# Dense chunks consumed two steps into the next round, and a residual added by the storing DMA, in a graph layer on one core

## The edit

The number of dense chunks goes from 50 to 51, that of gathered ones from 565 to 564. The dense chunk is taken at place 2 (`TURN`) of the round after the one whose steps carry its bursts. In place of the three plain rounds there are 14 gathered chunks ahead of the first super-round (`PRE`), and the last ten of these carry the bursts of the first dense chunk; the last chunk of all is dense. The psum banks of the bursts are five entries over three banks. The key row is loaded in two parts. The columns of `lanes` lie by feature and then by lane, so that `pick` reads and reduces contiguous elements. `move` becomes a tensor_tensor. The residual is stored to `out` in the first stage, and the last stage adds to it with an accumulating DMA from GpSimd's queue; `q` is loaded block by block into five tiles that are free then, four of them among the 14 chunks. The updates go in units of ten nodes over two banks, three units deep, in place of units of four over one bank, five deep. The shift by the bias is VectorE's for all blocks.

```diff
-UNIT = 4
-UNITS = 5
+UNIT = 10
+UNITS = 2
+UPDS = 3
-        ps_dense = [bank(4), bank(7)]
-        ps_upd = [bank(2 + u) for u in range(UNITS)]
+        ps_dense = [bank(4), bank(7), bank(4), bank(7), bank(2)]
+        ps_upd = [bank(2 + 2 * u, 2) for u in range(UPDS)]
 # sync
-                sp.dma_start(r_dram[lo:hi, :], xr[lo:hi, :]).then_inc(r_stored, 16)
+                sp.dma_start(out_v[lo:hi, :], xr[lo:hi, :]).then_inc(r_stored, 16)
...
-            sp.wait_ge(burst_done, STEPS * S + 1)
-            sp.wait_ge(lane_hot_ready, STEPS * S + 1)
-            sp.wait_ge(dense_ready, T * S + 1)
-            for lo, hi in parts:
-                sp.dma_start(hq[lo:hi, :], q_dram[lo:hi, :]).then_inc(reloaded, 16)
-                sp.dma_start(xr[lo:hi, :], r_dram[lo:hi, :]).then_inc(reloaded, 16)
+            for j in range(PRE):
+                n = SLOTS * RAW + j
+                refill(n, ring(n), PRE0 + j)
...
+                if j % 2 == 0 and j // 2 < FB - 1:
+                    load_q(j // 2, q_back)
...
+            sp.wait_ge(burst_done, STEPS * DENSE)
+            load_q(FB - 1, last_q_back)
 # gpsimd
-            with pool.Fori(0, ROUNDS) as i:
+            with pool.Fori(0, MAINS // SLOTS) as i:
                 for k in range(SLOTS):
+                    gather(i * SLOTS + k, k)
+            for k in range(MAINS % SLOTS):
+                gather(MAINS - MAINS % SLOTS + k, k)
...
-            for i in range(FB - 2):
-                shift(i)
-            for i in range(FB - 1):
-                residual(i)
+            pool.wait_ge(r_stored, 32)
+            for i in range(FB):
+                pool.wait_ge(gelu_ready, i + 1)
+                nc.gpsimd.dma_start(out_v[:, final_cols(i)], y_blk[i], accum_op=ALU.add).then_inc(out_stored, 16)
+            pool.wait_ge(out_stored, 16 * FB)
 # vector
             def move(rel_c, w):
                 dve.wait_ge(hot_ready, w + 1)
-                nc.vector.tensor_scalar(rel_c, rel_c, -float(W), None, ALU.add).then_inc(rel_moved, 1)
+                nc.vector.tensor_tensor(rel_c, rel_c, width[:].broadcast_to([P, T]), ALU.subtract).then_inc(rel_moved, 1)
...
-                picked_v = picked.rearrange("p (a h) -> p a h", a=G)
+                picked_v = picked.rearrange("p (h a) -> p h a", a=G)
                 nc.vector.tensor_tensor(
-                    picked_v, ps_dense[t % 2][:, 0:G * H].rearrange("p (a h) -> p a h", a=G),
-                    mask[:, t, :].rearrange("p (a h) -> p a h", h=1).broadcast_to([P, G, H]),
+                    picked_v, ps_dense[t][:, 0:G * H].rearrange("p (h a) -> p h a", a=G),
+                    mask[:, t, :].rearrange("p (h a) -> p h a", h=1).broadcast_to([P, H, G]),
                     ALU.mult).then_inc(picked_ready, 1)
...
+                for p in range(SUPER):
+                    c, d = super_chunk(s, p), step_at(p)
                     first, base, end = end, next_base, load_end(c)
                     rel_c = rel[:, bass.ds(c * T, T)]
                     one_hot(rel_c)
+                    if d is None:
+                        make_mask(s + 1)
+                    elif d < STEPS - 1:
+                        lane_one_hot(s + 1, d + 1)
+                    elif not last:
+                        shift_key(s + 2, 0)
+                        lane_one_hot(s + 2, 0)
+                    if d == 0:
+                        pick(s, T - 1)
+                    elif d is not None and d % 2 == 0:
+                        pick(s + 1, d // 2 - 1)
+                    if d == 3:
+                        shift_key(s + 1, 1)
+                    if p + 1 == TURN:
+                        dense_argument(s, c + 1, super_place(TURN))
...
 # tensor
+                    if d is not None:
+                        burst(s + 1, d)
+                    windows(super_place(p), super_chunk(s, p), first, end)
...
+    dense = 51
```

More of the change, by code:

```diff
@@ L58, in gnn_layer @@
     STEPS = 2 * SLOTS
[L59 to L62, removed]
+    SUPER = STEPS + 1
+    DENSE = SIDES - RAW
+    S = DENSE - 1
+    PRE0 = MIX * RAW
+    PRE = MAINS - SLOTS * RAW - STEPS * S
+    SUPER0 = PRE0 + PRE
+    MAIN0 = SLOTS * RAW + PRE
+    FINAL = NCH - 1
     LANE = A1 * G
@@ L286, in mixed_chunk, with super_chunk, super_main, ring @@
             return i * MIX + k
[L288 to L292, removed]
+        def super_chunk(s, p):
+            return s * SUPER + SUPER0 + p
+        def super_main(s, d):
+            return s * STEPS + MAIN0 + d
+        def ring(n):
+            return n % SLOTS
+        def step_at(p):
+            return None if p == TURN else p - (p > TURN)
+        def super_place(p):
+            return 2 if p == SUPER - 1 else p % 2
+        def wait_for(engine, semaphore, value):
+            if not isinstance(value, int) or value > 0:
+                engine.wait_ge(semaphore, value)
+        KEY_PARTS = [(0, (T - 1) * P), ((T - 1) * P, T * P)]
         def place(k):
@@ L373, in mixed_round @@
                     load_stage(2 * i + 2, build)
-                refill(mixed_chunk(i, SLOTS), SLOTS, STEPS + 1 if last else MIX)
+                refill_side(i, mixed_chunk(i, SLOTS))
             sp.wait_ge(pad_zero, 1)
@@ L390, in _ @@
             sp.wait_ge(lane_ready, BUILDS + 1)
-            load_key(step_chunk(0, STEPS))
+            for part in range(2):
+                load_key(0, part)
             with sp.Fori(BUILDS + 1, RAW - 1) as i:
@@ L394, in _, with super_round @@
             mixed_round(RAW - 1, last=True)
[L396 to L401, removed]
-            sp.wait_ge(burst_done, STEPS * S + 1)
-            sp.wait_ge(lane_hot_ready, STEPS * S + 1)
-            sp.wait_ge(dense_ready, T * S + 1)
-            for lo, hi in parts:
-                sp.dma_start(hq[lo:hi, :], q_dram[lo:hi, :]).then_inc(reloaded, 16)
-                sp.dma_start(xr[lo:hi, :], r_dram[lo:hi, :]).then_inc(reloaded, 16)
[L409 to L421, removed]
+            sp.wait_ge(raw_turned, RAW)
+            for j in range(PRE):
+                n = SLOTS * RAW + j
+                refill(n, ring(n), PRE0 + j)
+                if j >= PRE - STEPS:
+                    next_key(0, j - (PRE - STEPS))
+                if j % 2 == 0 and j // 2 < FB - 1:
+                    load_q(j // 2, q_back)
+            def super_round(s, last=False):
+                for p in range(SUPER):
+                    d = step_at(p)
+                    if d is None:
+                        refill_side(s + RAW, super_chunk(s, p))
+                        continue
+                    if not last or d < SLOTS:
+                        refill(super_main(s, d), ring(MAIN0 + d), super_chunk(s, p))
+                    if not last:
+                        next_key(s + 1, d)
+            with sp.Fori(0, S - 1) as s:
+                super_round(s)
+            super_round(S - 1, last=True)
+            sp.wait_ge(burst_done, STEPS * DENSE)
+            load_q(FB - 1, last_q_back)
         @block.gpsimd
@@ L458, in _ @@
             pool.wait_ge(table_stored, 16 * 2 * NB)
-            with pool.Fori(0, ROUNDS) as i:
-                for k in range(SLOTS):
[L462 to L468, removed]
@@ L485, in _, with gather @@
-            for i in range(FB - 2):
-                shift(i)
-            for i in range(FB - 1):
-                residual(i)
+            def gather(n, k):
+                pool.wait_ge(idx_ready, n + 1)
+                pool.nop(nofuse=True)
+                for t in range(T):
+                    nc.gpsimd.indirect_dma_start(
+                        out=rows[:, k, t * H:(t + 1) * H], out_offset=None, in_=table[0:N, :],
+                        in_offset=bass.IndirectOffsetOnAxis(ap=idx[:, k, t:t + 1], axis=0),
+                    ).then_inc(rows_landed[k], 16)
@@ L548, in _, with message @@
             nc.scalar.copy(w_agg[:], ps_wagg[0:H + 1, 0:H]).then_inc(wagg_copied, 1)
[L550 to L554, removed]
+            act.wait_ge(consts, 9)
+            def message(n, k, c, at):
+                act.wait_ge(z_ready, n + 1)
+                nc.scalar.activation(msg[:, at, :, 0:H], rows[:, k, :].rearrange("p (t h) -> p t h", h=H),
@@ L591, in _, with super_round @@
                 mixed_round(i)
[L593 to L609 removed]
+            for j in range(PRE):
+                n = SLOTS * RAW + j
+                message(n, ring(n), PRE0 + j, j % 2)
+            def super_round(s):
+                for p in range(SUPER):
+                    d = step_at(p)
+                    if d is None:
+                        dense_message(s, super_place(p))
+                    else:
+                        message(super_main(s, d), ring(MAIN0 + d), super_chunk(s, p), super_place(p))
+            with act.Fori(0, S) as s:
+                super_round(s)
+            dense_message(S, 0)
+            def gelu(i):
+                act.wait_ge(shifted, i + 1)
+                nc.scalar.activation(y_blk[i], y_blk[i], ACT.Gelu_apprx_tanh).then_inc(gelu_ready, 1)
```

(147 more changed lines are left out.)

286 lines of the change are left out of this document (127 added, 159 removed).

## The program it belongs to

```python
h = jnp.maximum(_layernorm(x), 0.0)                       # eps 1e-5
msg = jnp.concatenate([h[src], edge_attr], axis=-1)
msg = jax.nn.gelu(msg @ W1 + b1) @ W2 + b2
agg = segment_sum(msg, dst, 12500)
y = jnp.concatenate([h, agg], axis=-1) @ W3 + b3
y = (y - mean(y)) * rsqrt(var(y) + 1e-6) * ln_scale + ln_bias
out = x + (jax.nn.gelu(y) + h)
```

## Baseline

| | |
|---|---|
| time, median of 3 runs | 3819.84 us (3818.52 to 3821.63) |
| the profiled execution | 3818.97 us, span 3817.2 us |
| PE busy (TensorE matmul) | 3221.1 us, 84% |
| POOL busy (GpSimd) | 2875.3 us, 75% |
| DVE busy (VectorE) | 1817.9 us, 48% |
| ACT busy (ScalarE) | 486.6 us, 13% |
| chain that ended last, by engine | POOL 40%, PE 25%, issue 18%, DVE 6%, DMA 5% |
| granted TensorE clock, 1000 to 3500 us | 0.95 |
| granted TensorE clock, 3640 to 3740 us and from there to the end | 0.54 and 0.50 |

### Profiler output for the unedited kernel

One profiled execution on the slowest core, in us unless ns is written; L12 is line 12 of the kernel. 1 busy time (PEld: TensorE's weight loads), 2 busy tenths in 40 slices (PEclk: granted clock), 3 DMA queues, 4 the chain that ended last, 5 costly groups with the idle time before them and its releaser, 6 DMA issues.

```text
span 3817.2 us, 66793 instructions
## 1 busy us (share of the span) xinstructions
PE 3221.1 (84%) x17506; PEld 1745.2 (46%) x17807; DVE 1817.9 (48%) x3794; ACT 486.6 (13%) x1288; POOL 2875.3 (75%) x2901
## 2 busy tenths in 40 slices
PE   2665798989989898989898989898998989898945
PEld 2444454444444444444444444444444444444425
DVE  5432454454444445444444444544444454444425
ACT  3321111111111111111111111111111111111112
POOL 7777777777777777777777777777777777777763
PEclk8555899999999999999999999999999999999965
DMA  7222111111111111111111111111111111111151
GB/s 206 71 67 57 41 36 40 37 40 36 40 36 39 38 36 40 36 40 36 40 36 40 37 40 36 40 36 40 36 40 36 36 40 36 40 36 40 36 100 39
DMA packets 170273, 174.89 MB, mean 46 GB/s; under 512 B 59368, under 2 KB 109576, under 8 KB 169374
## 3 DMA queue, kind: packets, MB, share of 16 engines
q0 software_dynamic: 92000, 94.39, 13.0%
q1 hardware_dynamic: 78005, 78.24, 7.6%
HBM read 156.18 MB, written 16.21 MB: 45 GB/s over the span
## 4 chain that ended last, share of the span: by engine, by line
POOL 40%; PE 25%; issue 18%; DVE 6%; DMA 5%; DVEq 2%; ACT 2%; POOLq 1%; SPq 0%; ACTq 0%
POOL rows L465 40%; PE psum L743 17%; DMA rows<-table,idx 4%; PE psum L724 4%; PE psum L688 3%; DVEq L955 2%; DVE rows L1024 1%; PE psum L803 1%; DVE region L993 1%; DVE region L1017 1%; DVE rows L931 1%; ACT msg L554 1%; DVE rows L1030 1%; ACT msg L597 1%; DMA raw<-in_x,src_all 0%
## 5 line engine op out<-in xcount | busy, mean ns | idle before, releaser
L465 POOL DMA_INDIRECT rows<-table,idx x2825 | 2795.4, 990 | 868.7 <-issue 844.3
L743 PE MATMUL psum<-region 128*128 128x512 bf16 x9450 | 2238.3, 392 | 102.2 <-DVE region L993 82.5
L743 PEld LDWEIGHTS psum<-region 128*128 128x128 bf16 x9750 | 969.1, 101 | 1379.0 <-issue 310.2
L724 PE MATMUL psum<-hot,msg 128*65 128x64 f32 x6250 | 521.3, 236 | 338.4 <-ACT msg L597 183.4
L724 PEld LDWEIGHTS psum<-hot,msg 128*65 128x65 f32 x6250 | 499.1, 150 | 511.0 <-DVE hot L935 408.1
L931 DVE TENSOR_TENSOR rows<-rows,psum 128x320 f32<-128x320 f32 x565 | 273.7, 484 | 756.3 <-DMA rows<-table,idx 752.6
L935 DVE TENSOR_TENSOR hot<-dst_all,iota 128x320 f32<-128x320 f32 x625 | 308.4, 493 | 674.4 <-issue 674.4
L554 ACT ACTIVATE msg<-rows 128x320 f32<-128x320 f32 x565 | 266.1, 471 | 2688.5 <-DVE rows L931 2688.4
L688 PE MATMUL psum<-w_edge,edge 81*128 81x320 f32 x1130 | 495.5, 524 | 44.0 <-issue 30.6
L993 DVE TENSOR_TENSOR region<-region,lane_key 128x896 bf16<-128x896 int32 x501 | 510.9, 1020 | 1.2
L949 DVE TENSOR_TENSOR sums_all<-sums_all,psum 65x64 f32 x625 | 134.4, 215 | 398.7 <-PE psum L724 394.7
(11 more groups left out here) (112 smaller groups left out, 496.5 us busy)
## 6 DMA issues: line engine op xcount, KB each, us to landing
rows<-table,idx POOLq DMA_INDIRECT x2825
edge<-in_edge_t SPq DMA_DIRECT2D x626, 40.0 KB
region<-in_src_row SPq DMA_DIRECT2D x51, 320.0 KB
hT_dram<-hT SPq DMA_DIRECT2D x10, 312.5 KB
hT<-hT_dram SPq DMA_DIRECT2D x10, 312.5 KB
region<-table SPq DMA_DIRECT2D x6, 512.0 KB, 3.9
region<-in_x SPq DMA_DIRECT2D x5, 600.0 KB
table<-sums_all SPq DMA_DIRECT2D x10, 300.0 KB
```

The lines of the kernel that those rows point to most:

```text
L465: nc.gpsimd.indirect_dma_start(out=rows[:, k, t * H:(t + 1) * H], out_offset=None, in_=table[0:N, :], in_offset=bass.IndirectOffsetOnAxis( ...
L724: last = nc.tensor.matmul(ps_seg[0:H + 1, 0:W], msg[:, place(k), t, :], hot[:, t, :], start=(t == 0), stop=(t == T - 1))
L743: last = nc.tensor.matmul(ps_dense[t % 2][:, 0:G * H], lane_hot[half][:, a - lo, :], lanes[:, a, piece, :], start=(a == 0 and piece == 0), ...
```

## A guess before measuring

The prediction took GpSimd's issue of gathers as the bound: 3819.8 - 6.5 - 8 - 6 = 3799 us, and a little more from less disturbed gathers gave 3796 us, with a range of 3762 to 3814.

## On the chip

New time over old: 1.0223, so slower.

The changed kernel takes 3904.72 us, median of 4 runs (3895.13 to 3912.96), the kernel before 3819.18 us (3817.25 to 3821.63). The ratio is 1.0223, 95% interval 1.0198 to 1.0248: slower by 2.2%, and by more than the noise, where faster by 0.6% was forecast.

The account below looks back on a forecast made before the run.

Parts of the forecast that it names:

- the unbroken stream of gathers: GpSimd's issue of gathers, taken as the bound: one stream of 3664 us in a span of 3817.2, becoming 3649 to 3650.
- the dense chunk's later turn brings nothing: Super-rounds: taking the dense chunk two steps later removes TensorE's 3.66 us wait, but gathers did not wait, so nothing gained.
- One gathered chunk fewer, 6.5 us: In GpSimd's stream of gathers: one gathered chunk fewer was to save 6.5 us.
- the wait of some 8 us during the reload: Gathers waited 8.6 us for indices while q and r came back; the change was to save about 8 us.
- VectorE would disturb the gathers a little less: Gathers less disturbed by VectorE were to bring a little more, taking the forecast from 3799 to 3796 us.
- the sum of 3799: The whole kernel's time after the counted savings: 3819.8 - 6.5 - 8 - 6 = 3799 us.
- The 46 ns of the mean above the usual 944: VectorE's disturbance per gather, mean 990 ns; falling or growing by a third was to move the time by 43 us.
- The range: Whole kernel: 3762 to 3814 us, set by the gathers' disturbance falling or growing by a third.
- The way to slower that was named: VectorE's altered operations stretch each gather by 20 ns: 56 us added, less 20 saved, 3856 us; chance of slower 0.08.
- The 6 us to be saved behind the last gather: Behind the last gather: 10 us saved between updates and last store, less about 4 us, gives 6 us.
- The 4 us set against the gain: Behind the last gather: about 4 us lost to a dense last chunk and an adding store from GpSimd.

## Afterwards

### Why the prediction was wrong

The main cause, shown: in the super-rounds the change puts the lane one-hot, a VectorE operation of 1 us with both inputs in SBUF, ahead of the next chunk's argument. There it more often runs just as one of GpSimd's gathers begins, and that gather is held until 0.8 us after the one-hot's end. The mean gather went from 990 to 1023 ns, which over 2820 of them is 95 us. With the argument put ahead of the one-hot again and all else of the change kept, the kernel takes 3779.3 us in place of 3904.7; with only this order swapped in the kernel before, that one takes 3909.9 in place of 3818.8.

- **That the kernel is bound by the unbroken stream of gathers** was right. The stream is 3743.6 of 3900.7 us after, and the chain that ended last went from 40% on GpSimd to 69%. Over the two kernels and six further runs, which moved or delayed single VectorE operations, the time goes with the mean length of a gather, from 980 ns at 3779 us to 1030 ns at 3935 us.
- **That the dense chunk's later turn brings nothing, since the gathers did not wait for it,** was right. TensorE's waits for the dense chunks' messages, 183.4 us in all before, are gone, and the kernel is no faster for it: fewer gathers (-6.5 us), shorter waits for indices (-7.8) and longer gathers (+95.1) account for the 80.7 us by which the stream of gathers grew.
- **One gathered chunk fewer, 6.5 us, and the wait of some 8 us during the reload** were right: five gathers at 1.297 us, and 7.8 us of waits for indices gone.
- **The expectation that VectorE would disturb the gathers a little less** (3 us off the sum of 3799) was the step that failed: the gathers became 95 us longer. The 46 ns of the mean above the usual 944 were treated as one rough amount that could fall or grow by a third. They are not one amount. In the kernel before, from 430 to 3730 us, about 400 of 2542 gathers are held, by up to 0.9 us each, and which ones is a matter of phase, that is, of where VectorE's operations start within the 1.25 us from gather to gather. The argument waits for rows that a gather has brought, and so tends to start beside a gather's start (330 of 558 within 0.2 us before, 395 of 545 after). The lane one-hot follows it: before, 396 of 496 start 0.40 to 0.45 us behind the argument, where a gather is mostly under way and passes. After the change 306 of 496 start 2.3 to 2.5 us behind it, and two gathers take 2.5; so 239 of them begin in the last 0.3 us ahead of a gather, where 64 did. The timeline of the kernel before had both kinds, held gathers and free ones, and the new place of the one-hot could have been laid over it.
- **The range** does not follow from its own working. A third of 46 ns a gather, 43 us, around 3796 gives 3753 to 3839, and 3762 to 3814 was stated. The measured 3904.7 us lies outside both.
- **The way to slower that was named, altered operations of VectorE stretching each gather by 20 ns more, to 3856 us,** had the right victim, the gather, and the wrong agent. The form of `move` costs nothing that shows: with it as a tensor_scalar again the kernel takes 3906.6 us. The two-part key and the new columns of `pick` were not put back by themselves, but they are all in the run of 3779.3 us. What counts is when the lane one-hot runs. One unused reduction of 0.7 us ahead of the one-hot makes the kernel before slower by 116 us, two of them by only 31, and one of them makes the changed kernel faster by 73. No theory of added work or of a later argument gives signs like these. The stretch was 33 ns and not 20.
- **The 6 us to be saved behind the last gather** (10 saved, less 4) became 3 us lost. From the end of the updates to the issue of the last store it was nearly as estimated, 9 us saved (22.8 us before, 13.9 after; the multiplication on VectorE that took 4.09 us beside GpSimd's additions takes 1.49 without them). But the updates start 11.5 us after the last gather's start instead of 7.3, since a dense chunk now comes last, and the last store takes 12.4 us from its issue to the end of the span, where a plain store took 4.6. The 4 us set against the gain were 12. The end of the changed kernel, in the timeline:

```profile
3828.31 46.12 PE L849 MATMUL psum<-w_agg,sums_all 65*125 65x64 f32 x200 [1.14 <-DVEq L1194]
...
3883.67 1.49 DVE L1213 TENSOR_TENSOR region<-region,scale_row 125x1280 f32<-125x1280 f32 x1
...
3888.28 0.83 POOL L522 DMA_DIRECT2D out<-region  x1 [2.79 <-ACT region L655]
```

The rest of the change is worth having: with the order put back it is 1.1% faster than the kernel before (ratio 0.9894). Of its 36 us in the profiled executions (3780.9 against 3817.2), 27 are the mean gather, 980 ns against 990, and 14 the chunk and the wait, less 6 us more behind the last gather. Fewer gathers are held there than before: the argument lies more steadily beside a gather's start (511 of 561 within 0.2 us, against 330 of 558), and only 50 lane one-hots, against 120, began in the 0.6 us ahead of one. Which part of the change steadies it was not isolated.

### What to carry to other kernels

Where GpSimd issues a steady stream of DMAs that sets the time, lay VectorE's operations with two SBUF inputs over the timeline of that stream and see where they start within its period: here the same one-hot cost 0.1 us or less when it began in the first half of a gather, and about 0.6 us when it began up to 0.6 us ahead of a gather. Before an operation is moved, work out its new place within that period. In the order of an engine's program, an operation put behind one that waits for a DMA inherits that DMA's phase, and this makes the place a thing one can choose.

### What the runs showed of the hardware

A gather of 0.94 us that begins while a VectorE operation with two SBUF inputs runs ends 0.8 us after that operation: at 2053.06 us of the changed kernel it took 1.80 us and ended 0.83 us behind the one-hot's end. A lane one-hot or `one_hot` that begins more than 0.05 us after the gather's start neither holds it nor is lengthened by it. Right at the gather's start it is the operation that waits: of 250 that began from 0.02 us ahead of it to 0.03 us behind it, from 430 to 3730 us of the eight kernels, 246 left the gather within 0.04 us of its 0.94, and 186 took 0.02 to 0.07 us longer than usual themselves. One that began 0.03 us ahead, and takes 1.15 us where 1.08 is usual:

```profile
2930.23 1.15 DVE L1056 TENSOR_TENSOR region<-region,lane_key 128x896 bf16<-128x896 int32 x1
2930.26 0.94 POOL L507 DMA_INDIRECT rows<-table,idx  x1 [0.30 <-issue]
```

The Trainium skill, in "SBUF — State Buffer", "SBUF: two separate sides", says that a VectorE operation with two SBUF inputs contends with a GpSimd operation that reads SBUF, and that the one that starts first gets the shared ports for its whole length. That one blocks the other, either way round, the traces show. But a gather that came first delays the one-hot by at most 0.08 us of its 0.94, so here the gather does not hold the ports for its whole length. What of a gather needs them was not isolated.

Operations with one input in psum, and reductions, hold nothing. In the kernel before, from 430 to 3730 us, 249 gathers began while `pick`'s reduction ran and 54 while its multiplication from psum ran, and none took more than 0.02 us above 0.944. In the changed kernel with the argument first, the gather that began at the same time as that multiplication took 0.94 us.

```profile
2019.52 0.69 DVE L1076 TENSOR_TENSOR region<-psum,mask 128x512 f32<-128x512 f32 x1
2019.52 0.94 POOL L507 DMA_INDIRECT rows<-table,idx  x1 [0.30 <-issue]
```

A tensor_scalar did hold some, though it has one input: in the kernel before the shift of the key, over 640 int32 elements in SBUF (line 1003, 0.48 us), ran as the gather of 599.00 us began, and that gather took 1.25 us and ended 0.81 us behind it. There are six such gathers, 1.8 us in all. In the changed kernel a shift that began while the gather of 1960.12 us ran (line 1048, 0.42 us) lengthened it too, to 1.06 us.

The Trainium skill, in "SBUF — State Buffer", "Who interferes with whom", says that a VectorE instruction with at most one SBUF input, outside its 2-port performance modes, doesn't contend with GpSimd. The psum multiplication and the reductions of these traces agree.

The last store of 640,000 bytes, issued by GpSimd and adding to DRAM, took 12.4 us from its issue to the end of the span, the plain one from SyncE's queue 4.6 us. What of this is the adding and what the queue was not tried. And the reduction of `pick` over contiguous elements took 686 ns where the strided one had taken 1028, for the same 512 elements. What this is worth in time was not isolated; the chain that ended last has 1% on VectorE.
